# Attention with its loops written out, and two of four heads normalised on VectorE in the fourth query tile

**Profiler page.** One profiled execution on the slowest core, in us unless ns is written; L12 is line 12 of the kernel. 1 busy time (PEld: TensorE's weight loads), 2 busy tenths in 40 slices (PEclk: granted clock), 3 DMA queues, 4 the chain that ended last, 5 costly groups with the idle time before them and its releaser, 6 DMA issues.

```text
span 871.8 us, 16389 instructions
## 1 busy us (share of the span) xinstructions
PE 769.8 (88%) x4556; PEld 656.7 (75%) x4556; DVE 666.1 (76%) x2184; ACT 624.8 (72%) x1532; POOL 503.2 (58%) x545
## 2 busy tenths in 40 slices
PE   4767988898797988998889899998798999999998
PEld 3646777777676867777777788876686887887887
DVE  3777789877769877889888799885666678777643
ACT  3455988898877988898889799997435665656232
POOL 1599999999999999999999999850000000000000
PEclk9787999999989999999999999999999999999999
DMA  9700000000000000000000000000000000000000
GB/s 237 255 1 1 1 2 2 0 2 2 4 2 2 2 1 2 2 1 2 1 2 2 9 30 1 2 1 1 1 1 1 1 2 1 1 1 25 25 25 25
DMA packets 15392, 14.68 MB, mean 17 GB/s; under 512 B 5793, under 2 KB 14433, under 8 KB 15041
## 3 DMA queue, kind: packets, MB, share of 16 engines
q1 hardware_dynamic: 13792, 11.41, 4.5%
q0 software_dynamic: 624, 2.12, 0.7%
q10 hardware_dynamic: 880, 0.04, 0.1%
HBM read 11.46 MB, written 2.10 MB: 16 GB/s over the span
## 4 chain that ended last, share of the span: by engine, by line
PE 52%; ACT 16%; DVE 16%; issue 14%; DVEq 1%; DMA 0%; ACTq 0%; SPq 0%
PE bank L590 10%; PE bank L592 10%; PE bank L591 10%; ACT prob L792 6%; PE bank L1409 5%; ACT prob L774 3%; ACT pt_hi L801 2%; PE bank L1436 2%; PE bank L1438 2%; DVE o_b L1099 2%; PE bank L1374 1%; DVE pt_lo L1093 1%; PE bank L1423 1%; PE bank L565 1%; PE bank L1426 1%
## 5 line engine op out<-in xcount | busy, mean ns | idle before, releaser
L724 POOL TENSOR_SCALAR hot<-idx_gu,lut 128x256 f32<-128x256 bf16 x165 | 191.9, 1163 | 16.7
L774 ACT ACTIVATE prob<-bank,bias_m 128x128 f32<-128x128 f32 (+3 forms) x256 | 136.9, 535 | 23.4 <-DVE bias_m L1052 22.0
L1052 DVE CUSTOM_DVE_ANT_0 bank<-bank,mask 128x128 f32<-128x128 f32 (+3 forms) x256 | 126.3, 494 | 30.5 <-issue 29.2
L1093 DVE TENSOR_TENSOR pt_lo<-bank,pt_hi 128x512 fp32r<-128x512 f32 x160 | 109.3, 683 | 33.3 <-ACT pt_hi L801 33.3
L792 ACT ACTIVATE prob<-prob,rden 128x128 f32<-128x128 f32 (+3 forms) x256 | 127.8, 564 | 8.9 <-DVE rden L1084 6.6
L729 POOL TENSOR_TENSOR w_gu<-w_gu,hot 128x256 f32<-128x256 f32 x165 | 121.9, 739 | 13.8
L1409 PE MATMUL bank<-ident,prob 128*128 128x128 f32 x640 | 101.2, 281 | 22.0 <-ACT prob L792 17.4
L801 ACT CAST pt_hi<-bank 128x512 fp32r<-128x512 f32 x160 | 94.7, 592 | 16.0 <-PE bank L1409 8.4
L1409 PEld LDWEIGHTS bank<-ident,prob 128*128 128x128 f32 x640 | 74.2, 142 | 41.2 <-ACT prob L792 26.8
L724 POOL TENSOR_SCALAR hot<-idx_dn,lut 128x256 f32<-128x256 bf16 (+1 forms) x90 | 96.4, 1072 | 9.1
L590 PE MATMUL bank<-kt_hi,qt_hi 128*128 128x128 f32 (+3 forms) x256 | 89.2, 348 | 10.4 <-ACT kt_hi L767 2.9
(11 more groups left out here) (207 smaller groups left out, 2137.7 us busy)
## 6 DMA issues: line engine op xcount, KB each, us to landing
x<-in_L_attn_a_x_dram SPq DMA_DIRECT2D x4, 512.0 KB, 7.2
wo_nat<-in_L_attn_a_wo_dram SPq DMA_DIRECT2D x1, 2048.0 KB, 13.4
out_dram<-x SPq DMA_DIRECT2D x16, 128.0 KB, 1.7
wqu<-in_L_attn_a_wq_up_dram SPq DMA_DIRECT2D x2, 768.0 KB, 8.8
wqr<-in_L_attn_a_wq_rope_dram SPq DMA_DIRECT2D x4, 192.0 KB, 7.7
raw_dn<-in_L_ffn_down_idx_dram POOLq DMA_DIRECT2D x1, 688.0 KB, 10.5
raw_gu<-in_L_ffn_gate_idx_dram POOLq DMA_DIRECT2D x1, 640.0 KB, 7.9
raw_gu<-in_L_ffn_up_idx_dram POOLq DMA_DIRECT2D x1, 640.0 KB, 8.5
```

Of the source, the lines that this page charges most:

```text
L724: nc.gpsimd.tensor_scalar(dst, idx[:, c:c + n], float(v), lut[:, v:v + 1], ALU.is_equal, ALU.mult).then_inc(lut_hot, 1)
L774: nc.scalar.activation(prob[:, n % 2, h, 0:w], bank[2 + h % 2][:, 0:w], ACT.Exp, bias=bias_m[:, n % 2, h:h + 1], scale=-1.0, accum_out=den ...
L1052: nc.vector.tensor_tensor_reduce(out=bank[2 + h % 2][:, 0:w], in0=bank[2 + h % 2][:, 0:w], in1=mask[:, TB * P - w:TB * P], scale=1.0, scal ...
L1093: nc.vector.tensor_tensor(pt_lo[:, c % 2, :, :].rearrange("p h d -> p (h d)"), bank[4 + c % 2][:, :], pt_hi[:, c % 2, :, :].rearrange("p h ...
```

**Old kernel.**

| what | before |
|---|---|
| median of 3 runs | 870.6 us (866.78 to 875.28) |
| the profiled execution | 873.62 us, span 871.8 us |
| mean granted TensorE clock | 0.971 |
| TensorE, VectorE, ScalarE, GpSimd busy | 769.8, 666.1, 624.8, 503.2 us |
| chain that ended last | TensorE 52%, ScalarE 16%, VectorE 16%, issue 14% |
| ScalarE normalising (L792), 256 instructions | 127.8 us, 564 ns each |
| VectorE low part of the probabilities (L1093), 128x512, 160 instructions | 109.3 us, 683 ns each |

**Reference program.**

```python
scores = jnp.einsum('bqhd,bkhd->bhqk', q, k) * scale
causal = jnp.tril(jnp.ones((seq_len, seq_len), dtype=bool))
scores = jnp.where(causal[None, None], scores, -jnp.inf)
probs = jax.nn.softmax(scores.astype(jnp.float32), axis=-1).astype(q.dtype)
out = jnp.einsum('bhqk,bkhd->bqhd', probs, v)
out = out.reshape(bs, seq_len, NH * D_V)
return out @ wo.T
```

**Patch.** The loop over periods becomes straight code on the three engines (three periods of constants in place of a register), and so does the loop over stores. In units 12 to 15 heads 2 and 3 are normalised by VectorE, one slot stage earlier than ScalarE did it; the transposes wait for both counts.

```diff
+def on_dve(n, h):
+    return tile_of(n % UNITS) == TB - 1 and h >= 2
+def by_dve(n, k=0):
+    whole, rest = divmod(n, UNITS)
+    in_batch = [on_dve(m, h) for m in range(UNITS) for h in range(G)]
+    return whole * sum(in_batch) + sum(in_batch[:G * rest + k])
+def by_act(n, k=0):
+    return G * n + k - by_dve(n, k)
...
-            with sp_.Fori(0, BATCH) as b:
+            for b in range(BATCH):
                 for t in range(TB):
                     sp_.wait_ge(f_add, BATCH * TB + b * TB + t + 1)
-                    sp_.dma_start(outr[bass.ds(b, 1), :, t, :].rearrange("a p d -> (a p) d"),
-                                  x[:, bass.ds(b * TB + t, 1), :].rearrange("p a d -> p (a d)")).then_inc(stored, 16)
+                    sp_.dma_start(outr[b, :, t, :], x[:, b * TB + t, :]).then_inc(stored, 16)
...
             def normalise(b, n, h):
+                if on_dve(n, h):
+                    return
...
-            with act.Fori(0, BATCH - 2) as b:
+            for b in range(BATCH - 1):
                 for s in range(LEAD, UNITS + LEAD):
                     act_slot(s, b, b + 1)
-            for s in range(LEAD, UNITS + LEAD):
-                act_slot(s, BATCH - 2, BATCH - 1)
...
             def recip(b, n, k):
                 dve.wait_ge(s_exp, 1 + b * HEADS * TB + G * n + 2 * k + 2)
-                free_after(dve, norm_a, 4 * (b * UNITS + n - 2) + 2 * k + 2)
+                if on_dve(n - 2, 2 * k):
+                    free_after(dve, norm_d, b * by_dve(UNITS) + by_dve(n - 2, 2 * k + 2))
+                else:
+                    free_after(dve, norm_a, b * by_act(UNITS) + by_act(n - 2, 2 * k + 2))
...
+            def normalise(b, n, h):
+                if not on_dve(n, h):
+                    return
+                w = (tile_of(n) + 1) * P
+                dve.wait_ge(recip_s, 2 * (b * UNITS + n) + h // 2 + 1)
+                nc.vector.tensor_scalar(prob[:, n % 2, h, 0:w], prob[:, n % 2, h, 0:w],
+                                        rden[:, n % 2, h:h + 1], None, ALU.mult).then_inc(norm_d, 1)
...
                 do(row_max, s - 2, 0)
                 between(4)
+                do(normalise, s - 3, 2)
                 between(5)
+                do(normalise, s - 3, 3)
                 between(6)
...
                 if j == 0:
-                    pe.wait_ge(norm_a, 4 * (b * UNITS + n + 1))
+                    pe.wait_ge(norm_a, b * by_act(UNITS) + by_act(n + 1))
+                    if on_dve(n, G - 1):
+                        pe.wait_ge(norm_d, b * by_dve(UNITS) + by_dve(n + 1))
```

More of the change, by code:

```diff
@@ L231, in build @@
         s_mm, s_max, s_exp = sem("s_mm"), sem("s_max"), sem("s_exp")
-        recip_s, norm_a = sem("recip_s"), sem("norm_a")
+        recip_s, norm_a, norm_d = sem("recip_s"), sem("norm_a"), sem("norm_d")
         pt_mm, pt_hi_s, pt_lo_s, pv_mm = sem("pt_mm"), sem("pt_hi_s"), sem("pt_lo_s"), sem("pv_mm")
@@ L1115, in between @@
                         return
-                    if not isinstance(nb, int):
+                    if nb < BATCH - 1:
                         if s == 9 and 3 <= k < 3 + TB:
@@ L1190, in _ @@
                     dve_xt(1)
-            with dve.Fori(0, BATCH - 2) as b:
+            for b in range(BATCH - 1):
                 for s in range(LEAD, UNITS + LEAD):
                     dve_slot(s, b, b + 1)
-            for s in range(LEAD, UNITS + LEAD):
-                dve_slot(s, BATCH - 2, BATCH - 1)
             for s in range(LEAD, UNITS + DEPTH):
@@ L1515, in _ @@
                     pe_xt(1)
-            with pe.Fori(0, BATCH - 2) as b:
+            for b in range(BATCH - 1):
                 for s in range(LEAD, UNITS + LEAD):
                     pe_slot(s, b, b + 1)
-            for s in range(LEAD, UNITS + LEAD):
-                pe_slot(s, BATCH - 2, BATCH - 1)
             for s in range(LEAD, UNITS + DEPTH):
```

**Forecast.** The prediction took the seam's 3.53 us of issue and the fourth tile, with TensorE and ScalarE about equally loaded, as the bounds. Its terms, 4.5 + 4.8 + 2.8 = 12.1 us off 870.6, gave about 859 us, range 849 to 868 us.

**Outcome.** Change in run time: -1.5%.

| | before | after |
|---|---|---|
| median | 868.78 us (866.78 to 875.28, 4 runs) | 858.03 us (856.07 to 861.01, 4 runs) |
| ratio of the times | | 0.9852, 95% interval 0.9811 to 0.9892 |
| the profiled execution | 873.62 us, span 871.8 us | 861.01 us, span 859.2 us |
| mean granted TensorE clock | 0.971 | 0.974 |

The change is 1.5% faster. The page after, its first part: busy time of each engine, share of the span, instructions.

What follows compares the result with a forecast made beforehand.

Steps and rivals of the forecast that it cites:

- The seam's period is 4.5 us longer, and written-out code gives that back.: Seam between the attention loop's two iterations: the period holding it is 4.5 us longer; writing out the code saves that.
- The stores' loop counts 0.: Store loop at the chain's end: writing it out leaves that end where it is, counted as 0.
- The fourth tile gives 7.6 us: half of what TensorE leaves free.: Fourth tile: VectorE normalising two heads saves 0.4 us in 12 slots (4.8 us) and 0.7 us in four (2.8 us).
- The strongest way to end slower: both multiplications delay the row maxima by 1.36 us a unit, 21.8 us in all.: Fourth tile, 16 units: VectorE's multiplications delay row maxima and exponentials, 21.8 us, about 888 us; slower by over 1%: chance 0.08.
- The sum.: Whole kernel: seam 4.5 us plus fourth tile 4.8 and 2.8 us, 12.1 us off 870.6 us.

**Why the forecast of about 859 us held, and what its terms were worth.**

The main cause is the seam between the two iterations of the attention loop, by the traces. There TensorE, VectorE and ScalarE each jumped back, and TensorE idled 3.53 us and went on at a granted clock of 0.56, near its 1.2 GHz level, from 238.9 to 245 us:

```profile
238.91 0.79 PE L1423 MATMUL bank<-pt_hi,v_hl 128*128 128x512 f32 x1 [3.53 <-issue]
```

```profile
238.90:245.00 6.10, 6.09 (x24) 5.52 (x25) 3.22 (x12) 3.85 (x12) 5.65 (x6) 0.56 0.02 5
```

Written out, the same work takes 14.96 us instead of 20.42 us, 5.5 us less. With all loops written out and nothing else changed the kernel took 865.9 us against 871.4 us, 4.0 us less by the ratio (1.3 to 6.7). The second cause, VectorE normalising two heads in the fourth query tile, gave 5.4 us alone (2.8 to 8.0; 866.2 us), and 2.3 to 4.4 us in the traces of the fourth tile. The seam comes first by the traces, in which it is the same 5.5 us in each kernel without loops; the timings do not order the two.

Point by point:

- **"The seam's period is 4.5 us longer, and written-out code gives that back."** The mechanism was right. The size came from comparing two periods that differ also in other things (in the later one the clock was 0.83 from 280 to 290 us); the seam itself is 5.5 us. The term was 1 us too small in the trace, and within the interval of the timing. The idle was seen, but not the slower work behind it, about 2.2 us of the 5.5 us, which the comparison of periods had in it unnamed.
- **"The stores' loop counts 0."** Nearly so. From the start of the last pair of additions to the end of the span it was 3.33 us before and 3.39 us with the loops kept, and 3.03 and 3.05 us with them written out: 0.3 us, from single executions.
- **"The fourth tile gives 7.6 us: half of what TensorE leaves free."** This is the term that was mis-sized. Over the four fourth tiles the change won 3.2 and 2.3 us in its two profiled executions, and 4.4 us with the loops kept. Relieving ScalarE was worth more than forecast: with the two heads' normalising left out on both engines the fourth tile fell by 12.4 us and the kernel to 853.1 us, 18.4 us under before. VectorE's load took most of it back, although a unit's two multiplications took only 1.1 us on the mean (18.2 us in 16 units), where up to 1.36 us had been estimated. In the third batch's fourth tile VectorE went from 38.51 to 42.67 us busy, beside TensorE's 43.80 us of 48.98 us, and each of the three periods, a batch with the start of the next, got a longer wait of TensorE for VectorE's rope, the rotation of the next batch's first queries: 2.5 to 3.0 us, where it was 1.5 to 1.6 us. The clock behind it was 0.64 or 0.65 in five of six stretches, where it had been 1.00. The forecast had no term for these two.
- **"The strongest way to end slower: both multiplications delay the row maxima by 1.36 us a unit, 21.8 us in all."** The multiplications do cost, but less, and by another path. Against the kernel that leaves them out the change loses 9 to 10 us of the fourth tile (187.3 and 188.2 us against 178.1 us). ScalarE's wait for the row maxima did not grow steadily there (4.0 and 6.8 us, against 5.3 us without them); TensorE's waits for the rope and for the low parts of the probabilities did (11.7 and 11.4 us, against 6.7 us), and its own work took 4.3 and 5.7 us longer at the lower clock. What the change loses stays below what relieving ScalarE gives.
- **The sum.** 12.1 us was forecast; 12.9 us (9.4 to 16.4) was measured first and 9.7 us (6.9 to 12.6) again. That the forecast came within 1 us of the first measurement is partly luck: a seam taken too small stood beside a fourth tile taken too large, and the second measurement lies 2.4 us below it. In the profiled pair, 12.6 us apart, 5.5 us lie in the seam, 3.2 us in the fourth tile, and about 3.6 us ahead of the attention's first unit (1.7 us) and behind its last (1.9 us), where nothing of the computation was changed. The kernel with only TensorE's loop written out shows 1.5 and 0.1 us there, and the change's second profile 0.8 and 0.4 us, so these 3.6 us are not shown to be the change's.

The Trainium skill, "Runtime: NRT & Kernel Launch", section "Instruction fetch mechanics", says that a taken branch to a target outside the fetched window makes the engine wait for a fetch. This trace agrees: at the seam only instruction queues moved data, three packets in one queue when TensorE alone jumped, and the idle before its next instruction was 3.7 us. That the fetch is what it waited for was not isolated by a run.

**What to carry to other kernels.**

Where several engines run loops in step, look in the chain for "issue" at the iteration's seam and at the clock after it, and take "issue" for a jump only on an engine that has one (VectorE showed 4.2 us of it without). Write the loops out on all of them, since an engine that still jumps can hold the others (4.6 of 5.5 us came back with TensorE's loop alone, and 3.5 of 5.5 us stayed with TensorE's alone written out). Before work is moved to an engine that is less busy, read what in-order work stands behind the place where it is put: here the rope of the next batch, about 1 us later, cost TensorE a longer wait and, in five of six stretches, its full clock. A run that leaves the moved work out altogether shows what the relief alone is worth (12.4 us) and what the new place takes back.

**What the runs showed of the hardware that was not expected.**

- The multiplication of a pair of heads on VectorE does not have one duration. In the change's timeline of VectorE:

```profile
200.72 1.51 DVE L1110 TENSOR_SCALAR prob<-prob,rden 128x512 f32<-128x512 f32 x2
...
587.37 0.88 DVE L1110 TENSOR_SCALAR prob<-prob,rden 128x512 f32<-128x512 f32 x2
```

  While GpSimd builds weights, a pair took 0.97 to 1.51 us; after GpSimd's last instruction, at 582.95 us, it took 0.88 us. With the loops kept, GpSimd ended at 581.96 us and the pairs at 584.01 and 591.05 us took 0.88 us as well. One at 576.13 us, with GpSimd still at work, did too, and there GpSimd's own instruction, which started 0.01 us later, took 1.00 us instead of 0.61 us:

```profile
574.95 0.61 POOL L740 TENSOR_SCALAR hot<-idx_dn,lut 128x96 f32<-128x96 bf16 x1
...
576.13 0.88 DVE L1113 TENSOR_SCALAR prob<-prob,rden 128x512 f32<-128x512 f32 x2
576.14 1.00 POOL L740 TENSOR_SCALAR hot<-idx_dn,lut 128x96 f32<-128x96 bf16 x1
```

  Contention between the two engines fits all of this, and was not isolated by a run. The Trainium skill, "GPSIMD Engine Reference", section "Specifications", says that GpSimd's SBUF interfaces are shared with VectorE, and that it contends with VectorE instructions that run in a two-port performance mode or have two SBUF inputs. The durations fit this; whether the multiplication is such an instruction no run here shows.
- Apart from the stretches behind the jump and behind the rope, lower clock lies at different places in the profiled executions: in the kernel before at 280 to 290, 410 to 430 and 590 to 610 us (0.83, 0.92, 0.91, 0.97 and 0.86 by tens), in the run with only the loops written out at 400 to 420 us alone, in the change at 270 to 280, 330 to 350 and 400 to 420 us. The executions of the kernel before spread from 865.6 to 877.2 us, and the longer ones among them mostly have the lower mean clock (0.967 at 877.2 us, 0.988 at 865.7 us).
